# One tensor-tensor comparison for three pick matrices on VectorE

**Profiler page.** How to read it: one execution, slowest core, us unless ns; L and a number is a source line. 1 busy time by engine, 2 the same in 40 slices (tenths; PEclk the granted TensorE clock), 3 DMA queues, 4 the chain that set the end, 5 groups by cost and what they waited for, 6 DMA issues and landing times.

```text
span 553.5 us, 12437 instructions
## 1 busy us (share of the span) xinstructions
PE 445.6 (81%) x3151; PEld 401.2 (72%) x3151; DVE 417.1 (75%) x1920; ACT 341.5 (62%) x1045; POOL 407.1 (74%) x425
## 2 busy tenths in 40 slices
PE   2034999779878869887888988979988988989984
PEld 1024888668767759777787978869987878978873
DVE  8888599899997759999668784574675656666556
ACT  1011367667666647775775765775776767778676
POOL 5777777777777777777777777777777777777760
PEclk9999999999999989999998998997999999999998
DMA  3632346555555575566565565654665556666553
GB/s 118 175 83 54 85 125 168 138 150 154 162 150 154 149 198 152 148 169 157 145 167 139 148 172 139 172 162 131 177 172 154 154 155 186 167 174 173 153 153 105
DMA packets 122821, 82.84 MB, mean 150 GB/s; under 512 B 15164, under 2 KB 115684, under 8 KB 122718
## 3 DMA queue, kind: packets, MB, share of 16 engines
q1 hardware_dynamic: 108958, 53.63, 34.3%
q0 software_dynamic: 13792, 28.41, 20.2%
HBM read 56.08 MB, written 26.71 MB: 150 GB/s over the span
## 4 chain that ended last, share of the span: by engine, by line
PE 35%; DMA 22%; DVE 20%; POOL 10%; issue 9%; ACT 3%; ACTq 1%; SPq 0%; POOLq 0%; DVEq 0%
DMA ring<-in_x,chunk_src 16%; PE bank L971 13%; POOL ring L520 10%; PE bank L994 8%; PE bank L995 7%; DMA x_in<-in_x 4%; DVE pick L772 3%; PE bank L947 3%; PE bank L990 3%; DVE words L632 2%; DVE words L642 2%; DVE y L782 2%; DVE stats L802 2%; DVE moves L629 2%; PE bank L976 1%
## 5 line engine op out<-in xcount | busy, mean ns | idle before, releaser
L520 POOL DMA_INDIRECT ring<-in_x,chunk_src x391 | 383.3, 980 | 119.8 <-issue 87.8
L1080 ACT COPY sums_t<-bank 128x170 f32 x391 | 117.6, 301 | 158.0 <-PE bank L976 100.6
L971 PE MATMUL bank<-pick,ring 128*128 128x171 f32 (+1 forms) x782 | 146.5, 325 | 61.3 <-DMA ring<-in_x,chunk_src 49.3
L971 PEld LDWEIGHTS bank<-pick,ring 128*128 128x128 f32 x782 | 119.6, 197 | 76.0 <-issue 42.1
L994 PE MATMUL bank<-wsum_t,x_t 128*128 128x128 f32 (+1 forms) x782 | 168.6, 298 | 0.0
L1107 ACT ACTIVATE result<-y,minus_mean,rstd 128x128 f32<-128x128 f32 x387 | 161.3, 482 | 1.2 <-DVE minus_mean L825 1.2
L995 PE MATMUL bank<-wn_t,sums_t 128*128 128x128 f32 (+1 forms) x782 | 155.0, 281 | 0.0
L782 DVE SCALAR_TENSOR_TENSOR y<-bank,x_in 128x384 f32<-128x384 f32 x131 | 72.7, 555 | 107.6 <-PE bank L995 93.2
L994 PEld LDWEIGHTS bank<-wsum_t,x_t 128*128 128x128 f32 (+1 forms) x782 | 121.3, 196 | 23.3 <-issue 23.3
L995 PEld LDWEIGHTS bank<-wn_t,sums_t 128*128 128x128 f32 (+1 forms) x782 | 122.3, 197 | 0.0
L772 DVE TENSOR_SCALAR pick<-columns,local 128x172 f32<-128x172 f32 x391 | 101.7, 315 | 0.2
(11 more groups left out here) (119 smaller groups left out, 170.1 us busy)
## 6 DMA issues: line engine op xcount, KB each, us to landing
x_in<-in_x SPq DMA_DIRECT2D x130, 192.0 KB
out<-result SPq DMA_DIRECT2D x130, 192.0 KB
ring<-in_x,chunk_src POOLq DMA_INDIRECT x391
degrees_t<-degrees_dram SPq DMA_DIRECT2D x130, 2.2 KB
dst_padded<-in_dst SPq DMA_DIRECT2D x1, 390.6 KB
src_padded<-in_src SPq DMA_DIRECT2D x1, 390.6 KB
edge_src<-in_src SPq DMA_DIRECT2D x1, 390.6 KB
edge_dst<-in_dst SPq DMA_DIRECT2D x1, 390.6 KB
```

Source lines behind the costliest of these rows:

```text
L520: nc.gpsimd.indirect_dma_start(ring[:, c % RING, :], None, x, bass.IndirectOffsetOnAxis(ap=chunk_src[:, c:c + 1], axis=0)).then_inc(gather ...
L971: ins = mm(into[:, frame:frame + SPAN + carried], ring[:, c % RING, :], pick[tau % DEEP][:, c % TRIO, 0:SPAN + carried], start=(c == 0), s ...
L1080: nc.scalar.copy(sums_t[:, bass.ds(at, SPAN)], bank_of(("sums", c // BANKFUL))[:, frame:frame + SPAN]).then_inc(sums_placed, 1)
```

**Old kernel.**

- median of 3 runs: 557.03 us (555.73 to 560.33)
- the profiled execution: 555.48 us, its span 553.5 us
- TensorE busy: 445.6 us (81%), 3151 matmuls
- VectorE busy: 417.1 us (75%), 1920 instructions
- GpSimd busy: 407.1 us (74%), 425 instructions
- ScalarE busy: 341.5 us (62%), 1045 instructions
- mean DMA rate: 150 GB/s

**Reference program.**

```python
def _L0_gnn_ref(x, W_self, b_self, W_neigh, b_neigh, edge_index):
    h_self = x @ W_self.T + b_self
    src, dst = (edge_index[0], edge_index[1])
    messages = x[src] @ W_neigh.T + b_neigh
    h_neigh = jax.ops.segment_sum(messages, dst, num_segments=x.shape[0])
    return jax.nn.relu(h_self + h_neigh)
edge_index = jnp.stack([src, dst])
x = _layernorm(x + _L0_gnn_ref(x, ...), axis=-1)   # eps 1e-5
```

**Modification.** The three picks of a trio, each a comparison of the row of column numbers with one scalar per partition, become one comparison of two tensors of 128 x 3 x 172. The first operand repeats the row of column numbers for each of the three chunks (stride 0 in the middle dimension), the second repeats each chunk's local node number along the 172 columns (stride 0 in the innermost dimension). The last trio has one chunk only. What is written and the semaphore's count are the same.

```diff
                 if tau >= DEEP:
                     dve.wait_ge(chunks_summed, TRIO * (tau - DEEP + 1))
-                for c in chunks_of(tau):
-                    ins = v.tensor_scalar(pick[tau % DEEP][:, c % TRIO, :], columns[:], local[:, c:c + 1], None, ALU.is_equal)
-                ins.then_inc(pick_built, 1)
+                c0, n = tau * TRIO, len(chunks_of(tau))
+                v.tensor_tensor(pick[tau % DEEP][:, 0:n, :], columns[:].unsqueeze(1).to_broadcast([P, n, SPAN + 2]),
+                                local[:, c0:c0 + n].unsqueeze(2).to_broadcast([P, n, SPAN + 2]), ALU.is_equal).then_inc(pick_built, 1)
```

**Effect.**

| | before | after |
|---|---|---|
| median | 557.39 us (4 runs, 555.73 to 560.33) | 565.96 us (4 runs, 564.45 to 569.86) |
| span of the profiled execution | 553.5 us | 563.1 us |
| VectorE busy | 417.1 us | 403.8 us |
| GpSimd busy | 407.1 us | 417.3 us |

The account below looks back on a forecast made before the run. The prediction took GpSimd's gathers to set the pace from 60 us on. It took 2 us of VectorE's saving off 557 us for 555 us, and predicted 555.5 us, between 549.5 and 566 us.

Parts of the forecast that it names:

- What bounds the kernel: From 60 us on, GpSimd's gathers set the pace: one per 1.25 us, 0.94 us of work and 0.30 us gap.
- The saving on VectorE: Per trio, one comparison of about 0.70 us replaces three picks of 0.78 us, saving 0.08 us, some 10 us in all.
- the busier stretch: Some 180 us, about 48 trios, before about 240 us, where VectorE also packs later chunks; afterwards the gain is nil.
- At most 4 us can come back, about half: In the busier stretch, 0.08 x 48 = 4 us at most returns; about half expected, as GpSimd sets the pace there too.
- the other side: Two-tensor SBUF reads lengthen one gather per trio by 0.08 us, 10 us in all, giving 567 us; slower by over 1%: 0.25.

Follow-up runs that it names:

- its control: The changed kernel with three PSUM banks for sums and the column numbers copied into PSUM, the comparison still reading both inputs from SBUF: 563.95 us, ratio 1.0137.

**Why the prediction was wrong.**

**Main cause.** The change costs 8.6 us because a gather of GpSimd that is issued while the merged comparison is in flight is held until about the end of the comparison, and GpSimd sets the kernel's pace. From 60 us on the picks stretched 43 gathers by 3.3 us in all before, and 38 gathers by 12.0 us after. All gathers together took 383.3 us before and 393.6 us after, their idle time 119.8 us in both, and the span grew by 9.6 us. Putting the column numbers into PSUM shows that the merged comparison holds them by reading both inputs from SBUF: with the same instruction of the same length the kernel took 553.4 us in place of 563.95 us, and of 58 gathers that were issued during a pick none was stretched.

**What bounds the kernel: right.** The prediction said that GpSimd's gathers set the pace from 60 us on, 0.94 us of work and a gap of 0.30 us. The spans follow them in all traces but one. With the gathers' busy time and their idle time taken off, 50.4 us of the span are left before, 49.7 after, 49.9 with three two-tensor comparisons, 51.0 with the column numbers in PSUM, 51.3 in its control and 50.2 with the comparison done twice for 56 trios; only with a maximum in place of that second comparison are they 54.3, in an execution of 571.99 us, 4.7 us above the median of that kernel; what made it longer was not traced.

**The saving on VectorE: right in kind, its size too low.** Foreseen were 0.08 us per trio, some 10 us; the picks went from 101.7 to 88.1 us, 13.6 us. The new comparison took 0.67 us, foreseen 0.70. Little of it was worth any time: the rest of the span without the gathers fell by 0.7 us (50.4 to 49.7), and VectorE's idle time ahead of the residual grew from 107.6 to 130.1 us. The prediction let the busier stretch end at about 240 us, with a wait in each step behind it; in the trace before the packing lasts to 270 us, and of the 77 steps behind that 16 have no wait ahead of the residual.

**"At most 4 us can come back, about half": this step failed.** The forecast took 2 us off the time for what VectorE gives back, and added nothing for the gathers, whose own time it took as fixed. Their time was not fixed: they grew by 10.3 us. The prediction named that as the other side and gave it 0.08 us per trio, 10 us, hence 567 us. That sum came within 1.1 us (10.3 / 131 = 0.079 us per trio; measured 565.96 us), but by luck in its size: it was the gap between the mean gather of two stretches, laid on one gather of each trio, whereas 38 gathers were stretched by a pick, by 0.32 us each. And it stood only as the less likely case.

**Why it was held less likely.** The prediction took as evidence one gather that kept its 0.94 us beside three picks, at 353.69 us. That gather had started 0.41 us into the 0.74 us of three short picks, where 0.11 us was left of the one that it met. The same trace has 43 gathers that were stretched by a pick, one by 0.15 us. And the gather of 1.41 us at 220 us, which the prediction gave as not keeping its time beside picks, ran beside a predicated copy of words, which reads two tensors from SBUF; the trace before shows 30 gathers issued during such packing, 19 stretched, 4.8 us lost, and 53 issued during the residual (one tensor from PSUM, one from SBUF), none stretched. That long two-tensor instructions hold gathers, on which the sign of the change hangs, was there to be read, though not as a clean split: 9 of the 11 gathers issued during a shift of words, which reads one tensor from SBUF, were stretched too, by 1.3 us in all.

**Length of one instruction.** Three comparisons of two tensors, one per chunk, took more of VectorE's time (106.1 us) than one of 516 elements (88.1 us) and yet gave back much of the loss: the kernel took 560.47 us in place of 565.96 us, with 6.5 us lost by the gathers during picks. Of the 8.7 us more that the picks cost the gathers, 3.2 us (3.3 to 6.5) come with two tensors in place of a tensor and a scalar, at an unchanged size, and 5.5 us (6.5 to 12.0) with the merging. What is paid is mostly the rest of the one instruction that a gather meets: after the change a gather with 0.54 us of the pick left took 0.42 us more, and one with 0.60 us left took 0.48 us more.

**What the instruction reads.** The Trainium skill, in SBUF — State Buffer, section "Who interferes with whom", says that a VectorE instruction with two SBUF inputs contends with a GpSimd instruction that reads SBUF, that one with a single SBUF input outside the two-port modes does not, and that the loser is blocked for the whole instruction. By that rule the residual, the statistics, the maximum and the comparison with one input in PSUM leave the gathers alone, and the traces agree: of 56, 64, 20 and 58 gathers issued during them, one was stretched, by 0.10 us. The old picks had one tensor input in SBUF, and 43 of 77 gathers were stretched a little; the same section counts a tensor_scalar in a two-port mode among the instructions that contend. No run here told apart whether that mode is what held them.

**What stays open.** Of the 10.3 us, 8.7 us are told by gathers that start during a pick; of the other 1.6 us, 0.9 us fell on the 19 gathers before 60 us and the rest on other VectorE instructions, and why these cost more was not tried. Which side waits when both start together is open too: most gathers that started up to 0.13 us before a pick kept their time, but one at 126.45 us of the changed kernel, 0.08 us before its pick, took 0.58 us more, and one in the kernel with the maximum, 0.13 us before its pick, 0.63 us more. Nor was it tried why a gather of the kernel with three short comparisons per trio waited 1.11 us, to the end of six in a row.

**What to carry to other kernels.**

Where GpSimd's indirect DMAs set the pace, look at what VectorE reads at the moment at which they are issued, and at how long that one instruction is: here one comparison of two tensors in place of three with a scalar saved 13.6 us of VectorE's time and raised the gathers' waits for it from 3.3 to 12.0 us. Price a merged instruction by the gathers issued while it is in flight, each times the rest of it, and sort the gathers of the trace before by the instruction in flight at their start; one gather is no evidence. If the merged form is wanted, one operand in PSUM kept its length (673 ns) and took the wait away: at the price of one of four PSUM banks for the sums, that kernel took 553.4 us, 0.5% less than the kernel before, which took 556.29 us alongside it.

**What the runs showed of the hardware.**

A gather that starts within a comparison of 128 x 516 elements with both inputs in SBUF is stretched by the rest of the comparison less 0.12 to 0.13 us (39 of the 40 with at least 0.14 us to come, in the kernel after), while one that had begun 0.17 us before such a comparison was not touched (0.94 us). A comparison of 516 float elements took the same time with one input in PSUM (673 ns) as with both in SBUF (675 ns), and with both broadcasts of stride 0 it stayed under the 0.70 us that is the estimate from a plain product of 800 elements (0.99 us) and a residual of 384 (0.56 us).
